# Own queries and keys projected, moved and split tile by tile, context behind the first maxima, weight packing earlier

### Which function is being tuned?

```python
x = x + mamba(layernorm(x))            # 4 x 512 x 128, inner 256, 16 states, scan over tokens
h = mha(y, y, y, causal=True)          # y = layernorm(x), 16 heads of 8
x = x + mha(h, ctx, ctx)               # queries from h, keys and values from the context
x = x + moe(layernorm(x))              # top 1 of 8 experts, 128 -> 512 -> 128
```

### Which lines change?

In the scan stage the packing of the output weights goes from (1,0) to (0,2) and from bank 7 to bank 6, no state sum is put off, the turn of the second chunk's inputs follows the drive of (0,3), and GpSimd's small jobs change places. After the scan, keys and queries of each own tile have projections, moves and splits of their own, keys first. The context's projection and moves go behind the first eight score maxima. The order of picks, stack copies and maxima, and some banks, change with it.

```diff
@@ gpsimd @@
-            CARRY_AT = {(0, 4): 0, (0, 5): 2, (0, 6): 4, (0, 7): 6}
+            CARRY_AT = {(0, 5): (0, 2), (0, 6): (4,), (0, 7): (6,)}
+            SCALE_AT = {(0, p): ((0, p + SCALE_AHEAD),) for p in range(SCALE_AHEAD)} | {(0, 5): ((1, 0), (1, 1))}
...
+                if s == (0, 3):
+                    second_dt()
+                if s == (0, 4):
+                    second_u()
+                for of in SCALE_AT.get(s, ()):
+                    scale_turned(*of)
                 if s in POOL_WEIGHS:
                     weigh_second(*s)
-                if s == (0, 2):
-                    second_dt()
-                if s == (0, 3):
-                    second_u()
...
-                if s == (0, 5):
+                if s == (1, 0):
                     picks_k()
-                if s == (1, 2):
+                if s == (1, 3):
                     picks_q()
-                if s == (1, 0):
+                if s == (1, 5):
                     low_rows.by(pool.memset(k_stack[0:64, :, :].bitcast(FP32)[:, :, 0:CH // 2], 0.0), "k")
@@ scalar @@
+            act.wait_ge(pad_in, 16)
+            act.wait_ge(k0_sb.sem, k0_sb.at("bias"))
+            whole("k1", 0)
+            whole("q", 0)
+            whole("k1", 1)
+            whole("q", 1)
             ctx_copy()
...
             to_stack("q", 0, 1)
+            to_stack("q", 0, 2)
             to_stack("k1", 0, 1)
-            to_stack("q", 0, 2)
+            context()
             to_stack("q", 0, 3)
+            to_stack("k1", 0, 2)
+            to_stack("k1", 0, 3)
             to_stack("q", 1, 0)
             to_stack("q", 1, 1)
-            to_stack("k1", 0, 2)
-            to_stack("k1", 0, 3)
@@ vector @@
             values(0)
-            split1("q")
-            split1("k1")
-            split2("q")
-            split2("k1")
+            split1("k1", 0)
+            split1("q", 0)
+            split2("k1", 0)
+            split2("q", 0)
+            split1("k1", 1)
...
             k1_to_stack()
+            split2("k1", 1)
             values(1)
+            split1("q", 1)
+            split2("q", 1)
             reduce_self(0, 0)
@@ tensor, scan stage @@
             for s in order:
                 if s == (1, 5):
                     project_kv(0)
+                if nxt(*s, 3):
+                    drive(*nxt(*s, 3))
                 if s == (0, 3):
                     turn_second()
-                if nxt(*s, 3):
-                    drive(*nxt(*s, 3))
-                if s == (1, 0):
+                if s == (0, 2):
                     pack_wo()
-                    continue
-                if s == (1, 1):
-                    sum_states(1, 0)
@@ tensor, attention @@
             turn_own(0)
             turn_own(1)
-            keep_busy(2, 3)
-            project_kv(1)
-            project_ctx()
+            project_own(0)
+            project_own(1)
+            project_v(1)
...
+            def project_own(t):
+                pe.wait_ge(axnt.sem, axnt.at((1, t)))
+                pe.wait_ge(k0_sb.sem, k0_sb.at("bias"))
+                proj_ps.by(mm(k_own(t), wk1_heads[:, :], axnT[:, tile(CT + t)], start=True, stop=True), ("k1", t))
+                proj_ps.by(mm(q_own(t), mat("wq1"), axnT[:, tile(CT + t)], start=True, stop=True), ("q", t))
...
-            after(part0, "k1")
+            after(part0, ("q", 0))
+            pick("k1", 0, 0)
             pick("q", 0, 0)
-            after(ctx_sb, "v2")
+            after(m_x1, (1, CT - 1))
             pick("q", 0, 1)
...
             max_self(0, 3)
+            after(v_sb, ("v", T - 1))
+            pick("k1", 0, 1)
+            project_ctx()
             wait_stacked(pe, "q", 0, 2)
             max_self(0, 4)
-            after(gated, (1, CT - 1))
             max_self(0, 5)
             after(s_max, (0, 0))
             max_self(0, 6)
-            wait_stacked(pe, "q", 0, 3)
             max_self(0, 7)
+            after(ctx_sb, "v2")
+            pick("q", 0, 3)
+            after(s_max, (0, 2))
+            pick("k1", 0, 2)
+            after(s_max, (0, 3))
+            pick("k1", 0, 3)
+            wait_stacked(pe, "q", 0, 3)
+            pick("q", 1, 0)
```

More of the change, by code:

```diff
@@ L240, in decoder_kernel @@
         BANK = 512
-        Q_BANK = ((7, 1, 6, 4), (1, 7, 1, 5))
-        K_BANK = ((0, 7, 0, 3), (7, 6, 0, 3))
-        MAX_BANK = ((2, 7, 0, 3, 6, 5, 2, 4, 0, 3, 5, 2, 1, 4, 7, 6), (2, 0, 1, 3, 7, 6, 0, 4, 5, 3, 4, 1, 7, 0, 1, 4))
+        Q_BANK = ((7, 4, 6, 1), (1, 7, 1, 5))
+        K_BANK = ((0, 2, 0, 3), (7, 6, 0, 3))
+        MAX_BANK = ((5, 7, 0, 3, 6, 2, 5, 4, 0, 3, 5, 2, 1, 4, 7, 6), (2, 0, 1, 3, 7, 6, 0, 4, 5, 3, 4, 1, 7, 0, 1, 4))
         NM_BANK = ((0, 3, 5, 2), (1, 6, 1, 3))
@@ L266, in decoder_kernel @@
         own_bank = lambda t: 2 if t else 4
+        q_own = lambda t: ps[:, 3 if t else 0, 0:P]
+        k_own = lambda t: ps[:, 5 if t else 7, 256:256 + P]
         x_bank = lambda c: 2 if c else 6
@@ L360, in decoder_kernel @@
         packed = sig("packed", ["wo"])
-        proj_ps = sig("proj_ps", ["k0", "v0", "q", "k1", "v1", "k2", "v2"])
-        part0 = sig("part0", ["k0", "q", "k1", "k2"])
+        proj_ps = sig("proj_ps", ["k0", "v0"] + [(s, t) for t in range(CT) for s in ("k1", "q")] + ["v1", "k2", "v2"])
+        part0 = sig("part0", ["k0"] + [(s, t) for t in range(CT) for s in ("k1", "q")] + ["k2"])
         low_rows = sig("low_rows", ["k"])
@@ L366, in decoder_kernel @@
         k0_split = sig("k0_split", ["rest", 1, 2])
-        split = sig("split", [("q", 1), ("k1", 1), ("q", 2), ("k1", 2)])
+        split = sig("split", [(s, 0, j) for j in (1, 2) for s in ("k1", "q")] + [(s, 1, j) for s in ("k1", "q") for j in (1, 2)])
         v_sb = sig("v_sb", [("v", t) for t in range(T)])
@@ L624, in restack @@
                     if j:
-                        pool.wait_ge(split.sem, split.at(("k1", j)))
+                        pool.wait_ge(split.sem, split.at(("k1", 1, j)))
                     else:
-                        pool.wait_ge(part0.sem, part0.at("k1"))
+                        pool.wait_ge(part0.sem, part0.at(("k1", 1)))
                     restacked.by(pool.tensor_copy(restacked_k[32 * j:32 * j + 32, g - 1, :], pieces("k1")[j][32 * g:32 * g + 32, :]), (g, j))
@@ L719, in _ @@
                     pool.wait_ge(weighed.sem, weighed.at(back(*s)))
[L720 to L723, removed]
+                for p in CARRY_AT.get(s, ()):
+                    carry_state(p)
+                if s == (0, 3):
[4 more added lines that the diff above has]
+                    scale_turned(*of)
                 if s in POOL_WEIGHS:
                     weigh_second(*s)
-                if s == (0, 2):
-                    second_dt()
-                if s == (0, 3):
-                    second_u()
                 if s == (1, 1):
@@ L887, in first_part, with whole @@
                 part0.by(nc.scalar.activation(parts[s][:, 0, :], where, ACT.Identity, bias=bias), s)
-            def whole(s, where, bias):
-                act.wait_ge(proj_ps.sem, proj_ps.at(s))
-                return nc.scalar.activation(rest[s], where, ACT.Identity, bias=bias)
+            def whole(s, t):
+                act.wait_ge(proj_ps.sem, proj_ps.at((s, t)))
+                where, bias = (q_own(t), col("bq1")) if s == "q" else (k_own(t), bk1_heads[:, 0:1])
+                part0.by(nc.scalar.activation(rest[s][:, tile(t)], where, ACT.Identity, bias=bias), (s, t))
             def axnt_copy(c):
@@ L942, in _ @@
                     both = mats[:, MAT_AT["wo1"].start:MAT_AT["wo2"].stop].rearrange("p (a w e) -> p a w e", a=2, e=D)[:, :, 0:2, :]
-                    packed.by(nc.scalar.copy(both, ps[:, 7, :].rearrange("p (a w e) -> p a w e", a=2, w=2)), "wo")
+                    packed.by(nc.scalar.copy(both, ps[:, 6, :].rearrange("p (a w e) -> p a w e", a=2, w=2)), "wo")
                 if s == (1, 4):
@@ L956, in _, with context @@
             own_axnt_copy(1)
-            ctx_copy()
[L959 to L966, removed]
+            act.wait_ge(pad_in, 16)
[4 more added lines that the diff above has]
+            whole("q", 1)
+            ctx_copy()
+            def context():
+                act.wait_ge(proj_ps.sem, proj_ps.at("v2"))
+                first_part("k2", ps[:, 1, 0:SK], col("bk2"))
+                ctx_sb.by(nc.scalar.activation(k2_all, ps[:, 1, 0:SK], ACT.Identity, bias=col("bk2")), "k2")
+                ctx_sb.by(nc.scalar.copy(v2_all, ps[:, 1, 256:512]), "v2")
             def to_stack(s, i, u):
@@ L1257, in residual1, with split1, split2 @@
                 norm_stats(a_stat, lambda s: (c, s), x1, ast, amv, CT * c)
[L1259 to L1265, removed]
+            def split1(s, t):
+                dve.wait_ge(part0.sem, part0.at((s, t)))
+                split.by(nc.vector.tensor_tensor(mid[s][:, tile(t)], rest[s][:, tile(t)], high(rest[s])[:, tile(t)], ALU.subtract), (s, t, 1))
+            def split2(s, t):
```

(43 more changed lines are left out.)

### What did one profiled run look like?

The page is one execution under the profiler, slowest core; times in us unless marked ns, Lnnn a source line. Parts: engine busy times, 40 slices in busy tenths (PEclk is TensorE's granted clock), DMA queues, the critical chain, the costliest instruction groups (busy, mean ns, idle before and its releaser), DMA issues.

```text
span 175.2 us, 4263 instructions; the slowest of 8 cores (174.3 to 175.2 us)
## 1 busy us (share of the span) xinstructions
PE 162.1 (93%) x1576; PEld 115.7 (66%) x1582; DVE 126.8 (72%) x281; ACT 115.6 (66%) x280; POOL 56.6 (32%) x97
## 2 busy tenths in 40 slices
PE   7999699789989899899998899999899999989994
PEld 2445376366646566446775476877676989979894
DVE  3597879999999989936488974985039962647362
ACT  2598899999996998204777674886765556215310
POOL 6298297555989557230580000000000000000000
DMA  4760999833517421056331000000000000000000
GB/s 98 182 192 4 226 293 282 287 61 64 111 44 110 87 71 62 0 199 85 47 88 27 20 4 4 1 4 4 3 4 0 4 5 4 0 21 0 0 0 15
DMA packets 7784, 11.88 MB, mean 68 GB/s; under 512 B 2491, under 2 KB 5077, under 8 KB 7381
## 3 DMA queue, kind: packets, MB, share of 16 engines
q1 hardware_dynamic: 7085, 11.30, 26.0%
q10 hardware_dynamic: 680, 0.33, 0.8%
HBM read 10.46 MB, written 0.16 MB: 61 GB/s over the span
## 4 chain that ended last, share of the span: by engine, by line
PE 60%; DVE 18%; issue 10%; ACT 9%; DMA 2%; DVEq 0%; ACTq 0%
PE ps L1992 9%; PE ps L1712 8%; PE ps L2007 8%; DVE hs L1206 6%; PE ps L1913 4%; PE ps L1699 4%; DVE xc L1280 3%; PE ps L1889 3%; PE ps L1902 3%; ACT hs L1002 2%; DVE wy L1227 2%; PE ps L1593 2%; PE ps L1588 2%; PE ps L1939 2%; DMA x_tok<-in_x 2%
## 5 line engine op out<-in xcount | busy, mean ns | idle before, releaser
L1206 DVE TENSOR_TENSOR_SCAN hs<-dA,ps 128x1024 f32<-128x1024 f32 x15 | 34.0, 2274 | 0.0
L1712 PE MATMUL ps<-wy,ident 128*128 128x512 f32 x64 | 30.2, 598 | 0.5 <-POOL wy L652 0.5
L869 ACT ACTIVATE dA<-dts,a_neg 128x255 f32<-128x255 f32 x60 | 25.4, 494 | 0.0
L1342 DVE TENSOR_REDUCE nm<-ps 128x1 f32<-128x384 f32 (+1 forms) x32 | 18.0, 616 | 2.7 <-PE ps L1890 2.7
L1699 PEld LDWEIGHTS ps<-ident,hs 128*128 128x128 f32 x120 | 13.7, 141 | 7.7 <-issue 4.5
L853 ACT ACTIVATE hs<-uT,bt 128x256 f32<-128x256 f32 x42 | 18.2, 494 | 0.0
L1002 ACT ACTIVATE hs<-ps 128x768 f32<-128x768 f32 (+1 forms) x16 | 14.2, 915 | 5.8 <-PE ps L1905 5.8
L1712 PEld LDWEIGHTS ps<-wy,ident 128*128 128x128 f32 x64 | 11.1, 190 | 10.5 <-issue 7.4
L1699 PE MATMUL ps<-ident,hs 128*128 128x128 f32 x120 | 15.8, 274 | 2.4 <-ACT hs L853 1.6
L652 POOL TENSOR_TENSOR wy<-hs,w 128x512 f32<-128x512 f32 x11 | 14.0, 1276 | 7.4 <-DVE wy L1223 6.9
L2007 PE MATMUL ps<-w,wy 128*128 128x128 f32 x128 | 16.0, 278 | 0.0
(11 more groups left out here) (276 smaller groups left out, 323.5 us busy)
## 6 DMA issues: line engine op xcount, KB each, us to landing
w<-c_flat SPq DMA_DIRECT2D x16, 256.0 KB, 4.3
w<-in_w SPq DMA_DIRECT2D x1, 2048.0 KB
mats<-in_mats SPq DMA_DIRECT2D x1, 1028.0 KB, 8.6
w<-in_w SPq DMA_DIRECT2D x1, 1024.0 KB
w<-in_w SPq DMA_DIRECT2D x1, 768.0 KB
k_stack<-parts_k SPq DMA_DIRECT2D x6, 64.0 KB
k_stack<-parts_k SPq DMA_DIRECT2D x9, 38.5 KB
w_in<-in_w_in SPq DMA_DIRECT2D x2, 128.0 KB, 3.4
```

The costliest lines, as they stand in the source:

```text
L869: last = nc.scalar.activation(dA[:, order.index((c, p)) % DA_RING, d, n, 1:CH], dts[:, c, d, 1:CH], ACT.Exp, scale=a_neg[:, d, 2 * p + n:2 ...
L1206: scanned.by(nc.vector.tensor_tensor_scan(states, dA[:, k % DA_RING, :, :, :].rearrange("p d n t -> p (d n t)"), driven, 0.0, ALU.mult, AL ...
L1342: s_max.by(nc.vector.tensor_reduce(nm[:, i, h // GH, 0, h % GH:h % GH + 1], ps[:, MAX_BANK[i][h], 0:P * key_tiles(i)].unsqueeze(1), AX.X, ...
L1712: last = mm(two(ps[:, 5, :]), ident[:, :], wy[:, order.index((c, p)) % W_RING, :, n, :], start=(p == 0 and n == 0), stop=(p == PAIRS - 1 a ...
```

### How fast was the old version?

| what | before |
|---|---|
| time, median of 3 | 178.03 us (177.59 to 178.38) |
| profiled execution, its own time | 178.27 us |
| its span on the slowest core | 175.2 us (cores 174.3 to 175.2) |
| granted TensorE clock, each core | 1.00 |
| TensorE busy | 162.1 us (93%) |
| VectorE busy | 126.8 us (72%) |
| ScalarE busy | 115.6 us (66%) |
| GpSimd busy | 56.6 us (32%) |

### What did the forecast say?

The prediction took TensorE to close the scan stage and ScalarE's stack copies to pace the attention start. Scan -1.1 us (1.8 gained, 0.7 lost), attention zero: 178.03 - 1.1 = 176.9 us, 8 times in 10 between 175.7 and 178.3.

### Did it help?

Change in run time: +2.2%.

The changed kernel takes 182.28 us (median of 4 runs, 181.34 to 182.84) where the kernel before takes 178.17 us (177.59 to 178.38): a ratio of 1.0221, with a 95% interval of 1.0188 to 1.0254. The forecast was 176.9 us and faster.

What follows compares the result with a forecast made beforehand.

Steps and rivals of the forecast that it cites:

- The scan stage was to end 1.1 us earlier: End of the scan stage: moving the packing to step (0,2) gains 1.8 us, late drives cost 0.7, net 1.1 us.
- the packing's 1.8 us of TensorE: TensorE behind 57 us: packing moved to (0,2) lets the sum of (1,0) run before 57.48, taking 1.8 us out.
- The 0.7 us lost to late drives: Scan stage: drives of (0,7) and (1,0) come late, so a fully busy VectorE loses some 0.7 us.
- a queue near 49 us that had 0.54 us idle: TensorE in the scan stage: the moved packing sits ahead of this queue, whose little idle time makes drives late.
- The attention start was put at zero: Attention start: ScalarE copies stacks one after another, context moves only change place; zero, give or take 0.5 us.
- The maxima's start, some 2 us earlier: Attention start: first maxima come some 2 us forward, off the path; TensorE waits for last first-key copy at 94.53.
- The strongest way to the other side: Scan and attention start: 1.8 us return as stalls, ScalarE gaps add 1 us: 179.1; slower by over 0.5%: 0.14.
- scan stalls: Scan stage: late second-chunk turn and packing delay ScalarE's copy and the drives, so the 1.8 us come back.
- two gaps of ScalarE around the context: Attention start: two new ScalarE gaps around the context's move add 1 us.

### Why was the prediction wrong?

The main cause, outright: the tile by tile attention start brings the first score maximum forward by some 2 us, on top of the 1.4 us that the scan stage ends earlier, from 88.56 to about 85 us, into the time in which the nine transfers that carry the first keys into the key stack land (84.0 to 87.1 us, different from core to core; they are queued behind a load of 768 KB of experts' weights). Cores on which they land late wait up to 2.5 us, and TensorE, idle there and in a gap of 1.07 us that the new order leaves later on, then on some cores works for some 3.5 us at half its clock (granted 0.50, that is 1.2 GHz). The slowest of eight cores sets the time. With the experts' weight load moved out of the transfers' way the kernel took 179.7 us, with fillers in the gaps as well 178.29, against 182.28 for the change and 177.95 for the kernel before.

The books, in shares of the kernel before, one step added after another:

| step | ratio | adds |
|---|---|---|
| scan stage's part alone | 0.9959 | -0.41% |
| + attention part, without late landing and without gaps | 0.9996 | +0.37% |
| + the gaps open (clock) | 1.0076 | +0.80% |
| + the load back in front of the transfers (landing) | 1.0221 | +1.45% |

By the medians of the times the same four steps are -0.38, +0.57, +0.79 and +1.33%. The second step is the least sure of them, as the intervals of its two ratios overlap a little (one reaches up to 0.9975, the other down to 0.9969); the spans bear it out, 174.6 to 175.1 us in place of 173.5 to 174.3. The last two steps overlap: with the gaps filled and the load left in place the ratio was 1.0087 (about 1.011 with its two longest executions), and not the 1.0141 that the first, second and fourth step add up to.

Point by point:

- The scan stage was to end 1.1 us earlier, because the packing's 1.8 us of TensorE leave the closing queue and 0.7 us come back as late drives. Right in its mechanism. On core 4 the last gating starts 1.39 us earlier, and this part alone made the kernel 0.7 us faster (177.27 against 177.95 us). The 0.7 us lost to late drives didn't come: between 30 and 50 us VectorE stayed busy for 19.94 of 20 us, and its one longer wait behind that, 0.41 us at 53.90, is for a state sum. The forecast set the packing against a queue near 49 us that had 0.54 us idle; it ran at 35.93, in a step that TensorE had entered after 1.57 us of idle time. That the kernel gained only 0.7 us has in part the cause of the whole loss: with this part alone, three of eight cores already waited for the transfers of the first keys.
- The attention start was put at zero, give or take 0.5 us, since ScalarE's copies set the pace and the context only changes its place among them. Right about who sets the pace on a core that waits for no transfer, wrong in size. Before, the context's moves ran while the first picks were still under way on TensorE; the first stack copy began at 86.04. With the scan part alone it begins at 84.50, in the changed kernel at 84.05, 0.45 us earlier; but then the three moves (87.06 to 87.99) and the gap of 0.58 us behind them stand between the copies, and the last pair of key copies starts at 92.52 instead of 91.68. The first exponential is 1.11 us late against the kernel with the scan part alone. This term was mis-sized by about a microsecond and eats the scan stage's gain.
- The maxima's start, some 2 us earlier, was held to be off the path, as what follows waits for the same key copy anyway. This is the step that failed. The first maximum has a second thing to wait for, the transfers that carry the first keys into the stack, and the forecast never asked when they land. The trace of before had the answer: on its core 4 the DMA engines were 0.62 busy from 80 to 84 us and 0.44 from 84 to 86, the last transfer landed at 86.83, and the first maximum at 88.56 had 1.7 us to spare, on the other cores 1.0 to 2.4. The earlier end of the scan moves both (the first of the last six transfers is issued at 75.65 instead of 76.85 on core 4); the 2.2 us that the attention part adds move the maximum alone, and are more than seven of the eight cores had to spare. With the attention part alone, on seven of eight cores the first maximum started right behind the landing. On the slowest core the maximum waited 2.3 us.
- The cost of an idle TensorE was left out. The change also takes two fillers out, ahead of the projections (what that costs by itself was not run), and leaves gaps that weren't there; in the changed kernel's profiled execution five of eight cores show a mean clock of 0.99, before none.
- Only one core was read. Core 4, the one that the trace of before was read on, is undisturbed after the change too (174.8 against 175.2 us); the loss is all in the spread between cores.
- The strongest way to the other side was named as scan stalls and two gaps of ScalarE around the context, with 179.1 us. The second half is real (1.1 us), the first isn't, and the actual cause wasn't on the list.

Two pages bear on this. The Trainium skill, "DMA: Bandwidth & Descriptors", section "Queues, rings and completion order", says that an SP-issued transfer's descriptors are taken in ring order on each DMA engine. The trace agrees: the load of 768 KB, issued ahead of the six transfers on the same queue, moved at 332 GB/s from 76 to 78 us, and with it out of the way the engines were done with the six by 84 us instead of 86 on the slowest core. The Trainium skill, "TensorE: Matmul & The Clock Gate", section "What's actually happening", has the clock at one of two levels, 1.2 or 2.4 GHz, set by how busy the engine has been. The trace agrees: the granted clock of 0.50 and the same matmul at 0.53 us instead of 0.33 us are the lower level, and in the ten executions with the gaps filled and the load late no core fell below 0.997.

That the transfers land up to 3 us apart, on cores that issue the last of them within 0.6 us, comes with the load: without it the spread of the landings was 0.4 us. What stays open is why the load holds up some cores more than others, and which idle time costs clock. A wait of 1.9 us cost core 5 nothing, while 2.3 us cost core 1 some 3.5 us at half clock, and with the gaps filled a wait of 1.7 us did cost a core its clock. The gap of 1.07 us took the clock of cores 0, 2 and 6 and not that of core 4, and in the profiled execution with the load moved all eight cores had both gaps and kept theirs. No run here tells what decides it.

### What carries over to other kernels?

Before bringing an operation forward, list everything it waits for, not only what ended its wait in the old profile: a transfer that landed with 1 to 2 us to spare is invisible in the waits and in the chain, and becomes the wait once the rest is faster. Read the spans of all cores, since a metric of the slowest of eight turns any landing that varies into its worst case. And where an order leaves TensorE idle for a microsecond or more, price the clock behind it: here two short gaps cost 0.8% with the load moved, and eight filler matmuls took that back.

### What was unexpected of the hardware?

- Transfers of 64 KB from one part of a core's memory to another held the DMA engines at a share of 0.61 and moved only 63 and 75 GB/s (80 to 82 and 82 to 84 us), where a load of weights ran at 332 GB/s with a share of 0.87. The last of the nine, issued at 79.5 us, landed 7.2 us later.
- One load of 768 KB, queued ahead of them, spread the landing of the same transfers over 3.0 us on eight cores (84.0 to 87.1 us); without it they landed within 0.4 us of each other (84.3 to 84.7). In the kernel before the spread was 1.8 us with the load and 0.6 us without, though the spans of its eight cores differ by less than 1 us.
- A gap of 1.07 us in an otherwise busy TensorE, with 0.62 us of another one 5 us ahead of it, was followed by half the clock for some 3.5 us on three cores, and by no loss on a fourth with the same gaps.
